# Holding back the first layer's row gathers on GpSimd until the degree histogram is finished

**Trace summary.** One profiled execution on the slowest core, in us unless ns is written; L12 is line 12 of the kernel. 1 busy time (PEld: TensorE's weight loads), 2 busy tenths in 40 slices (PEclk: granted clock), 3 DMA queues, 4 the chain that ended last, 5 costly groups with the idle time before them and its releaser, 6 DMA issues.

```text
span 1475.4 us, 36460 instructions
## 1 busy us (share of the span) xinstructions
PE 1240.7 (84%) x7786; PEld 934.6 (63%) x7786; DVE 1202.7 (82%) x4569; ACT 954.2 (65%) x2650; POOL 874.4 (59%) x825
## 2 busy tenths in 40 slices
PE   1036389999999787877877499999999999999997
PEld 0022067877877676666666367777777777777774
DVE  7988778888888589999999658777778877777776
ACT  0000057777777577777777557777777777777776
POOL 5248777777000177776777277766666666666660
PEclk9997699999999899999999889999999999999999
DMA  1000257777666578888888513333333333333331
GB/s 35 0 9 22 52 167 212 212 216 210 191 193 187 173 237 265 265 263 263 266 262 262 193 54 110 109 108 105 103 102 106 105 108 107 108 108 107 107 105 71
DMA packets 154744, 216.87 MB, mean 147 GB/s; under 512 B 45230, under 2 KB 60240, under 8 KB 154696
## 3 DMA queue, kind: packets, MB, share of 16 engines
q1 hardware_dynamic: 129608, 190.52, 41.4%
q0 software_dynamic: 25088, 25.85, 7.3%
HBM read 163.80 MB, written 78.04 MB: 164 GB/s over the span
## 4 chain that ended last, share of the span: by engine, by line
PE 67%; DVE 20%; issue 5%; ACT 4%; DMA 2%; SPq 1%; DVEq 0%; ACTq 0%; POOL 0%; POOLq 0%
PE pA L1374 8%; PE pD L1454 6%; PE pB L1421 6%; PE pC L1460 6%; PE pC L1462 6%; PE pB L1416 5%; PE pA L1388 5%; PE pC L1374 4%; PE pB L1427 3%; PE pB L1426 3%; DVE fst L1130 3%; PE pA L1396 3%; PE pA L1397 3%; DVE early L1122 2%; DVE fhot L1113 2%
## 5 line engine op out<-in xcount | busy, mean ns | idle before, releaser
L853 POOL DMA_INDIRECT early<-in_x_dram,sidx x196 | 216.1, 1102 | 107.1 <-issue 95.3
L853 POOL DMA_INDIRECT ga<-hs_tab,sidx x100 | 114.9, 1149 | 184.4 <-DMA hs_tab<-go 138.6
L1416 PEld LDWEIGHTS pB<-w,aT 128*128 128x128 f32 x1568 | 205.9, 192 | 23.3
L1416 PE MATMUL pB<-w,aT 128*128 128x128 f32 x1568 | 206.6, 275 | 0.0
L1236 ACT COPY aT<-pA 128x512 f32<-128x512 f32 x196 | 114.7, 585 | 89.2 <-PE pA L1374 85.1
L853 POOL DMA_INDIRECT ga<-x_tab,sidx x100 | 101.3, 1013 | 92.8 <-issue 70.6
L1190 DVE TENSOR_TENSOR aT<-pC,early 128x512 f32<-128x512 f32 x98 | 67.8, 692 | 87.8 <-PE pC L1374 87.8
L853 POOL DMA_INDIRECT late<-hs_tab,sidx x96 | 111.4, 1160 | 40.6 <-issue 40.6
L853 POOL DMA_INDIRECT late<-x_tab,sidx x96 | 96.8, 1009 | 61.8 <-issue 61.5
L1224 ACT ACTIVATE go<-early,fnm,frs 128x128 f32<-128x128 f32 x300 | 125.7, 486 | 1.9 <-DVE fnm L1106 1.9
L853 POOL DMA_INDIRECT ga<-x_tab,didx x100 | 104.9, 1049 | 30.5 <-issue 30.5
(11 more groups left out here) (284 smaller groups left out, 3532.0 us busy)
## 6 DMA issues: line engine op xcount, KB each, us to landing
early<-in_x_dram SPq DMA_DIRECT2D x97, 256.0 KB
hs_tab<-go SPq DMA_DIRECT2D x50, 256.0 KB
gx<-hs_tab SPq DMA_DIRECT2D x50, 256.0 KB
x_tab<-go SPq DMA_DIRECT2D x50, 256.0 KB, 2.9
gx<-x_tab SPq DMA_DIRECT2D x50, 256.0 KB
gx<-in_x_dram SPq DMA_DIRECT2D x49, 256.0 KB
out_dram<-go SPq DMA_DIRECT2D x49, 256.0 KB, 2.5
late<-in_x_dram SPq DMA_DIRECT2D x48, 256.0 KB
```

Source lines behind the costliest of these rows:

```text
L853: nc.gpsimd.indirect_dma_start(out=dest, out_offset=None, in_=(x, hs_tab, x1_tab)[s][:, :], in_offset=bass.IndirectOffsetOnAxis(ap=index, ...
L1416: last = nc.tensor.matmul(pB[g.b][:, i * P:(i + 1) * P], aT[g.b][:, i * P:(i + 1) * P], (w1 if s == 0 else w2)[:, :], start=False, stop=i ...
```

**Starting point.**

| | before |
|---|---|
| median of 3 runs | 1478.43 us (1476.55 to 1479.36) |
| the profiled execution's own time | 1477.16 us |
| its span | 1475.4 us |
| PE busy | 1240.7 us (84%) |
| DVE busy | 1202.7 us (82%) |
| ACT busy | 954.2 us (65%) |
| POOL busy | 874.4 us (59%) |
| layer 1's gathers (L853, `early`) | 196, 216.1 us busy, mean 1102 ns |

**Task.**

```python
deg_out = segment_sum(ones, src); deg_in = segment_sum(ones, dst)
def conv(h, W, b):
    msgs = (h * rsqrt(max(deg_out, 1)))[src]
    return segment_sum(msgs, dst) * rsqrt(max(deg_in, 1)) @ W + b
h = relu(conv(relu(conv(x, W1, b1)), W2, b2))
x = layernorm(x + h)
e = relu(concat(x[src], x[dst]) @ We1 + be1) @ We2 + be2
agg = segment_sum(e, dst)
x = layernorm(x + x + relu(concat(x, agg) @ Wn1 + bn1) @ Wn2 + bn2)
```

**Patch.** The first six groups' gathers of layer 1 (twelve indirect DMAs) are issued as before. Ahead of the seventh group POOL waits until all 98 rounds of the histogram have been multiplied on PE. All other gathers, and the order of everything else, stay.

```diff
         LOADS = 8 + 2 + 4 + 2
+        AHEAD = 6
...
                 for g in range(G):
                     at = At(g, g % 4, g // 4)
+                    if s == 0 and g == AHEAD:
+                        pool.wait_ge(f_hist, NC)
                     landed(pool, ph.gathered, at, n_rows, 1)
                     if s:
                         after(pool, ph.summed, at, 4)
```

**Estimate beforehand.** The prediction took DVE to bound the histogram, with gathers stretching its tiles, and PE to bound layer 1, where moved gathers cost nothing. It summed 1478.4 - 3.3 = 1475.1 us, 8 times in 10 between 1472.6 and 1477.4.

**Outcome.** About level: a run takes 0.2% less time than it did.

| | before | after |
|---|---|---|
| median (20 runs each) | 1478.46 us (1476.55 to 1480.87) | 1475.48 us (1474.1 to 1478.65) |
| ratio | | 0.998, 95% interval 0.9973 to 0.9987 |
| the profiled execution's own time | 1477.16 us | 1477.29 us |
| its span | 1475.4 us | 1475.6 us |
| layer 1's gathers on POOL, busy | 216.1 us | 211.6 us |

The change makes the kernel faster by 2.98 us, by the interval between 1.9 and 4.0 us. The two profiled executions do not show this in their spans: the one of after is among the slower of its runs, 1.8 us above their median, and the one of before among the faster of its own.

A forecast was written before the change was run, and what follows sets the result against it.

The forecast's parts named there:

- What bounds the stretch: Histogram rounds 28 to 97: DVE sets the pace, gathers stretch every third second one-hot tile; without them 27.3 to 27.65 us.
- That it lies on the path: After the histogram: norms, tables and layer 1 follow its end, so all of the 3.1 to 3.4 us saved counts.
- What the moved gathers cost: Layer 1: PE sets the pace, so some 28 moved gathers cost nothing that shows; gathers end near 395 us, no group waits.
- The rival: Layer 1: each moved gather stretches two DVE tiles by 0.14 us, 28 cost 7.8 us, 1483 us in all; slower: 0.05.
- The size: Histogram: rounds 28 to 97 save 3.1 to 3.4 us, one long tile before the second block adds 0.14; 3.3 us taken.

**Why the prediction was right.**

Forecast was 1475.1 us in a range of 1472.6 to 1477.4, and faster by over 0.2% with 0.55; measured were 1475.48 us and 0.2%, at the edge between that case and the other likely one, within 0.2% (0.40).

- **What bounds the stretch.** The prediction said that the histogram's 98 rounds run at DVE's pace, and that a gather issued beside them stretches about every third second-one-hot tile from 0.31 to 0.45 us. Right, and it is the main cause of the measured gain. (One detail was not: it is not the tile that meets a gather, for all 98 did before, but the tile that runs when a gather ends, 30 of 98 before and 6 after; 35 tiles of before lay wholly inside a gather's time and kept 0.31 us.) With the gathers gone, rounds 28 to 97 took 27.58 us instead of 30.73 (forecast: 27.3 to 27.65), and the norms, which DVE makes from the histogram, began 3.13 us earlier, at 156.03 instead of 159.16 us. With 30 gathers of one word each put back there, and nothing else changed, the norms began at 159.24 us and the kernel took 1478.62 us, a ratio of 0.9999 to the kernel before.
- **What in a gather does it.** Left open by the prediction. The issue on GpSimd, not the data: gathers with 1/128 of the bytes stretched the tiles just the same, and 30 plain reads of 64 KB issued by SP, at 54 GB/s instead of 25, did not (norms at 155.91 us). What in the issue does it stays open (writing descriptors, handing them over, the DMA engines' fetching them), and so does whether GpSimd work without a DMA would do the same: neither was tried. The Trainium skill, "SBUF — State Buffer", section "Who interferes with whom", says that VectorE in a 2-port mode and GpSimd contend for a shared port pair, and that the second to issue blocks. No run here shows the ports themselves, nor in which mode the one-hot tiles run. A block for all of the gather's 1.01 us is not what the tiles show: the tile at its end loses 0.14 us, and the one before it nothing.
- **That it lies on the path.** Right: up to layer 1's first look-up (PE's first one-hot product there, L1405 before and L1408 after) the whole 3 us is kept, 186.24 us before and 183.17 after.
- **What the moved gathers cost.** The prediction took it for nothing, from PE's instructions per us with and without gathers. About right, by a coarse reading: single traces of layer 1, from its first store to the same late one, took 292.00 us before and 291.94 to 293.88 in the four kernels with late gathers. The medians show no price: the kernel with the one-word gathers, whose norms began 0.08 us later than before and whose real gathers ran to 413 us instead of 368, took 1478.62 against 1478.66 us, between 1.5 us less and 1.2 us more by the interval. The gathers of the changed kernel also ended near 407 us and not near 395, and still no group was seen to wait for its rows. The rival, 0.28 us for each moved gather and 1483 us in all, is refuted.
- **The size.** 3.3 us forecast; by the traces 3.15 us in rounds 28 to 97 and 0.14 in the first 24 rounds (from DVE's last instruction of the first block to its first of the second, 99.88 to 115.24 us before and 100.03 to 115.25 after), 3.29 in all, 0.137 us for each of the 24 tiles that are no longer long. At the end 2.98 us came out, with an interval (1.9 to 4.0 us) that holds 3.29. The pair of traces by itself would not have shown it: of 3.07 us at the first look-up it gives back 1.43 up to layer 1's first store, 1.22 up to a late one, and 0.62 behind that.

**What to carry to other kernels.**

Here an indirect DMA issued by GpSimd had a price on VectorE, even when its data were tiny: look whether the engine that sets the pace has instructions of two lengths, and what GpSimd does beside the long ones. Such gathers are best issued where VectorE has slack, if the data are not needed sooner: here 43 us of idling on GpSimd had no price that the medians show, and 0.14 us of VectorE for each of the 24 gathers that no longer ended on a one-hot tile was the whole gain. A gain of 0.2% is found in the traces by stage, not by two spans: those of this pair differed the wrong way.

**What the runs showed that was not expected.**

**When the clock rises at layer 1's start is worth 1.4 us, and differs from execution to execution.** PE does next to nothing from the histogram's end to the first look-up and then runs at half clock (0.50 granted, the level of 1.2 GHz). The timelines of PE show where a look-up product falls from 0.53 to 0.33 us. Before:

```profile
186.24 0.48 PE L1405 MATMUL pC<-hotc,hot 128*128 128x392 bf16 x1 [22.72 <-DVE hot L1161]
...
189.34 0.33 PE L1405 MATMUL pC<-hotc,hot 128*128 128x392 bf16 x1 [0.33 <-DVE srows_i L1168]
```

After:

```profile
183.17 0.49 PE L1408 MATMUL pC<-hotc,hot 128*128 128x392 bf16 x1 [22.78 <-DVE hot L1164]
...
191.89 0.53 PE L1408 MATMUL pC<-hotc,hot 128*128 128x392 bf16 x1
...
192.51 0.33 PE L1408 MATMUL pC<-hotc,hot 128*128 128x392 bf16 x1
```

In the trace of before the clock was full (2.4 GHz) about 3 us after PE's restart, in that of after 9 us. From the first look-up to the first store of layer 1 it took 19.05 us before and 20.48 after (186.24 to 205.29, 183.17 to 203.65): 1.4 us of the 3 us are given back here in this execution. The kernel with plain reads in the histogram, which clears POOL as the changed one does, had full clock after some 3.5 us and took 19.02 us; the one with 48 more gathers in layer 1 had it late again and took 20.49. The kernel with the one-word gathers, which keeps POOL at work in the histogram as the kernel before does, had it after 3.1 us and took 19.02. So the change does not force a late rise; two of three kernels with POOL idle in the histogram had one and neither of the two others, and whether the change makes it more likely is not settled by five traces. It is one reason why the spans of the pair don't show the gain; the next paragraphs have another, and what the pair loses behind layer 1, 0.6 us, stays open.

**Reads of row codes come late now and then, mostly while gathers run.** SP reads these codes for each group, 64 KB at a time, and DVE turns them into one-hot tiles. In layer 1, between 200 and 500 us, DVE waited for them in all 1.2 us before (4 times) and 2.9 us after (8 times):

```profile
DVE hot L1164 <- DMA t<-srow_tab: 1.9, 5, 0.6
DVE hot L1164 <- DMA kT<-srow_tab: 1.0, 3, 0.4
```

(the columns are us in total, times, longest). In both traces all of them lie before the last gather; the kernel with the one-word gathers has one of 0.15 us far behind it. One of them, in the timeline of after, and PE's wait that follows:

```profile
379.01 0.29 DVE L1164 TENSOR_SCALAR hot<-t,iota_p 128x256 bf16<-128x256 bf16 x1 [0.60 <-DMA t<-srow_tab]
...
380.68 0.33 PE L1408 MATMUL pD<-hotc,hot 128*128 128x392 bf16 x1 [0.53 <-DVE srows_i L1171]
```

The length of layer 1 is taken from its first store to the same late one. Before, after, and with the one-word gathers these are:

```profile
205.29 0.34 SPq L817 DMA_DIRECT2D hs_tab<-go  x1
...
497.29 0.33 SPq L817 DMA_DIRECT2D hs_tab<-late  x1
```

```profile
203.65 0.34 SPq L818 DMA_DIRECT2D hs_tab<-go  x1
...
496.87 0.33 SPq L818 DMA_DIRECT2D hs_tab<-late  x1
```

```profile
205.36 0.34 SPq L818 DMA_DIRECT2D hs_tab<-go  x1
...
497.30 0.33 SPq L818 DMA_DIRECT2D hs_tab<-late  x1
```

Over the traces the waits go with this length: 1.2 us and 292.00 before, 1.3 us and 291.94 with the one-word gathers, 2.3 and 292.93 with 48 more gathers, 2.9 and 293.22 in the changed kernel, 4.0 and 293.88 with the plain reads. The last four issue as many gathers or more in layer 1 after the histogram, and spread from 291.94 to 293.88; so the number of gathers alone does not set it, and whether the change shifts the odds is not settled by one trace of each.

**The other direction of the contention.** A gather that meets DVE's long comparison of the second block of `deg_in` (two SBUF inputs, 6272 columns) ends only after it. Before:

```profile
115.24 6.67 DVE L995 TENSOR_TENSOR late<-iota_b,dq 128x6272 bf16<-128x6272 bf16 x1
...
115.56 7.22 POOL L853 DMA_INDIRECT early<-in_x_dram,sidx  x1 [0.30 <-DMA early<-in_x_dram,sidx]
```

The gather took 7.22 us instead of 1.0 and ended at 122.78, 0.87 us behind DVE's instruction, while DVE's instruction took 6.67 us with it and 6.68 in the changed kernel, where no gather ran. Here it is GpSimd that pays. The Trainium skill, "GPSIMD Engine Reference", section "1. Specifications", names two cases of contention with GpSimd, VectorE's instructions in a 2-port mode and those with two SBUF inputs. The trace agrees on the second, with the numbers above; whether the stretched one-hot tiles are the first, no run here shows.
